# q and k of a two-block vision tower in fp32, in slots of 32 columns, with the scores of four heads a step on TensorE's row groups

## What was changed

q and k are no longer split. Block 1's scaled q and k and block 2's q and k go into fp32 slots of 32 columns, of which 16 hold values (17 with the maximum). One transpose turns four heads, so that head h of four lies on partitions 32h and up. Scores are fp32 matmuls over 16 or 17 rows, head h on the row group that starts at row 32h and into PSUM bank h of four; a step is four heads, and takes both pairs of banks before its first matmul. ScalarE makes all copies of turned q and k; VectorE adds the turned maxima to the slots' spare row. The bf16 split, its repeats and its remainders go. x has one buffer instead of two, loaded in halves, and the loop body is one iteration, not two; the orders of all engines change.

```diff
@@ -66,21 +62,21 @@
 
 ORDER = {
     "pe": """
-2t0 5a0 5a1 2t1 2t2 5a2 5a3 2t3 2t4 1p0 2t5 1p1 4t0 4t1 5e0 5a4 5a5 4t2 4t3 2a0 5e1 2a1 5g 2a2 4t4 4t5 2a3
-2e0 2a4 5n 2a5 4b0 3x 4b1 2e1 4b2 3g 5m 2g 4b3 4b4 5o 3d 4b5 2n 3q0 3v0 4u0 4u1 3q1 2m 3v1 0p 4u2 2o
+5a0 2t0 1p0 2t1 5a1 5e0 4t0 1p1 2t2 4t1 5a2 4t2 5e1 2a0 5g 2a1 2e0 2a2 5n 4b0 3x 2e1 4b1 3g 5m 2g 4b2 5o 3d 3q0
+3v0 2n 3q1 2m 3v1 4u0 4u1 2o 0p
 """.split(),
     "act": """
-2t0 5a0 5a1 2t2 5a2 5a3 2t4 1p0 1p1 4t0 5a4 5a5 4t2 2a0 2a1 5g 2a2 4t4 2a3 2a4 2a5 3x 3g 5m 2g 3d 1c 3q0 3v0
-4u0 4u1 3q1 2m 3v1 3c 4u2
+5a0 5a1 1p0 2t0 2t1 5a2 5a3 4t0 1p1 2t2 5a4 5a5 4t1 4t2 2a0 2a1 2a2 5g 2a3 2a4 2a5 3x 5m 3g 2g 3d 2m 3q0 3v0 3q1
+3v1
 """.split(),
     "vec": """
-2t1 2t3 2t5 4t1 1s 4t3 1f 4t5 3l 5n 4b0 4b1 4b2 3g 4b3 4b4 4b5 5o 4k 2n 0q 1w 0r 1z 0p 3w 2o 3z
+1s 1f 3l 5n 4b0 4b1 4b2 4b3 3g 4b4 4b5 0q 5o 2n 4k 0r 4u0 4u1 2o 0p
 """.split(),
     "pool": """
-2r 2v 5r 5v 4r 4v 1h 1y 3x 3y
+2r 5r 2v 5v 1h 4r 3x 4v
 """.split(),
     "sync": """
-0q 5o
+0q 0r 5o
 """.split(),
 }
...
@@ -159,22 +154,21 @@
         lower = sb("lower", [HALF, EXPERTS, EXPERTS])
 
 
-        x_rows = [sb(f"x_rows{k}", [ROWS, 2 * TOK, PATCH]) for k in range(2)]
+        x_rows = sb("x_rows", [ROWS, 2 * TOK, PATCH])
         row_sums = sb("row_sums", [ROWS, 2, TOK])
         pooled_rest = sb("pooled_rest", [128, TOK])
         pooled = sb("pooled", [128, TOK], BF16)
 
 
-        qk_flat = [sb(f"qk_flat{k}", [HALF, 2, 2, EMBED]) for k in range(2)]
-        qk_rest = [sb(f"qk_rest{k}", [HALF, 2, 2, EMBED]) for k in range(2)]
-        split = [sb(f"split{k}", [HALF, 2, 2, HEADS, PARTS * HD], BF16) for k in range(2)]
-        heads = [sb(f"heads{k}", [128, HEADS, 2, TOK], BF16) for k in range(2)]
-
-        raw = heads[1][:].rearrange("p h a t -> p (h a t)").bitcast(F32)
-        nat_qkv, nat_qkv2 = (raw[0:96, n * 6 * EMBED:(n + 1) * 6 * EMBED].rearrange("p (t c) -> p t c", t=6)
-                             for n in range(2))
-        nat_proj = heads[0][:].rearrange("p h a t -> p (h a t)").bitcast(F32)[0:96, 0:4 * EMBED].rearrange(
-            "p (k t c) -> p k t c", k=2, t=2)
+        qk_flat = sb("qk_flat", [HALF, 2, 2, EMBED])
+
+        qk_slots = [sb(f"qk_slots{k}", [HALF, 2, 2, HEADS, SLOT]) for k in range(2)]
+
+        qkT = [sb(f"qkT{k}", [128, QUADS, 2, TOK]) for k in range(2)]
+        max_slots = sb("max_slots", [HALF, 2, HEADS, SLOT])
+        nat_qkv = sb("nat_qkv", [96, 6, EMBED])
+        nat_qkv2 = sb("nat_qkv2", [96, 6, EMBED])
+        nat_proj = sb("nat_proj", [96, 2, 2, EMBED])
         values = [sb(f"values{k}", [128, 2, HEADS, 32]) for k in range(2)]
         probs = [sb(f"probs{k}", [128, 2, 4, 2 * TOK]) for k in range(2)]
 
...
         @block.sync
         def _(sp):
-            def load_x(b, odd):
-                for c in range(CHAN):
-                    dst = x_rows[odd][(c % CG) * PATCH:(c % CG + 1) * PATCH, (c // CG) * TOK:(c // CG + 1) * TOK, :]
+            def load_x(b, half):
+                for c in range(CG * half, CG * half + CG):
+                    dst = x_rows[(c % CG) * PATCH:(c % CG + 1) * PATCH, half * TOK:half * TOK + TOK, :]
                     sp.dma_start(dst.rearrange("p (i j) w -> p i (j w)", i=GRID),
-                                 x_dram[b, c]).then_inc(x_loaded[odd], 16)
+                                 x_dram[b, c]).then_inc(x_loaded[half], 16)
 
             sp.dma_start(cw_row[:], cw).then_inc(nat_loaded[0], 16)
-            sp.dma_start(nat_qkv, qkv1.rearrange("(t p) c -> p t c", p=96)).then_inc(nat_loaded[1], 16)
+            sp.dma_start(nat_qkv[:], qkv1.rearrange("(t p) c -> p t c", p=96)).then_inc(nat_loaded[1], 16)
             for k, w in enumerate((proj1, proj2)):
                 sp.dma_start(nat_proj[:, k], w.rearrange("(t p) c -> p t c", p=96)).then_inc(nat_loaded[2 + k], 16)
-            sp.dma_start(nat_qkv2, qkv2.rearrange("(t p) c -> p t c", p=96)).then_inc(nat_loaded[4], 16)
+            sp.dma_start(nat_qkv2[:], qkv2.rearrange("(t p) c -> p t c", p=96)).then_inc(nat_loaded[4], 16)
             sp.dma_start(nat_a[:], lora_a.rearrange("n r c -> (n r) c")).then_inc(nat_loaded[5], 16)
             sp.dma_start(nat_gate[:], gate).then_inc(nat_loaded[6], 16)
             for t in range(6):
                 sp.dma_start(nat_b[:, t], lora_b[:, 96 * t:96 * t + 96, :].rearrange("n p r -> p n r")
                              ).then_inc(nat_loaded[7], 16)
-            for b in range(2):
-                load_x(b, b)
+            for half in range(2):
+                load_x(0, half)
 
             sp.wait_ge(zeroed, 1)
             sp.dma_start(w_two[96:97, 1, 0:QK], bqkv2[0:QK].unsqueeze(0)).then_inc(nat_loaded[8], 16)
...
-            def steps(name, i, b, odd):
-                if name == "0q":
-
-                    if isinstance(b, int) and b + 1 >= BATCH:
-                        return
-                    sp.wait_ge(rows_summed, 2 * b)
-                    load_x(b + 1, 1 - odd)
+            def steps(name, i, b):
+                if name in ("0q", "0r"):
+                    half = int(name == "0r")
+                    sp.wait_ge(rows_summed, 2 * b - 1 + half)
+                    load_x(b, half)
                 if name == "5o":
                     sp.wait_ge(result_ready, b + 1)
                     sp.dma_start(out_dram[b], result[:]).then_inc(stored, 16)
 
-            iterations(sp, "sync", steps, first=STAGES + 1, last=BATCH - 2)
+            iterations(sp, "sync", steps)
             sp.wait_ge(stored, 16 * BATCH)
 
 
...
@@ -452,16 +427,12 @@
 
                     gp.wait_ge(rs1_ready, b + 1)
                     gp.wait_ge(qk1_copied, 2 * b + 2)
-                    flat = slots_of(0)[3]
-                    nc.gpsimd.tensor_tensor(flat, flat, rs1[:, 0:LN1].unsqueeze(2).to_broadcast([HALF, 4 * HEADS, HD]),
-                                            ALU.mult).then_inc(scaled, 1)
-                if part == "y":
-
-                    slots, q, kk, _, rest = slots_of(k)
-                    gp.wait_ge(mid_ready[k], b + 1)
-                    for rows, at in ((q, 2), (kk, 5)):
-                        nc.gpsimd.tensor_tensor(slots[:, rows, at], rest[:, rows], slots[:, rows, 1], ALU.subtract
-                                                ).then_inc(lo_ready[k], 1)
+                    gp.wait_ge(turned[0], QUADS * b)
+                    nc.gpsimd.tensor_tensor(
+                        qk_slots[0][:].rearrange("p a s h c -> p (a s h) c")[:, :, 0:HD],
+                        qk_flat[:].rearrange("p a s (h d) -> p (a s h) d", d=HD),
+                        rs1[:, 0:LN1].unsqueeze(2).to_broadcast([HALF, 4 * HEADS, HD]), ALU.mult).then_inc(scaled, 1)
+
             gp.wait_ge(zeroed, 1)
             gp.wait_ge(nat_loaded[8], 64)
             iterations(gp, "pool", steps)
...
@@ -485,13 +456,13 @@
                                ).then_inc(attended_ready[k], 1)
                 nc.scalar.copy(attended[k][:, 2, :], bank(A1)[:, 0:TOK]).then_inc(attended_ready[k], 1)
 
-            def copy_heads(k, b, u):
-                act.wait_ge(turned[k], PAIRS * b + u + 1)
-                heads_free(act, k, b, u)
-                nc.scalar.copy(heads[k][:, 2 * u:2 * u + 2].rearrange("p h a t -> p (h a t)"),
-                               bank(T0 + u % 2).bitcast(BF16)[:, 0:4 * TOK]).then_inc(heads_act[k], 1)
-
-            def steps(name, i, b, odd):
+            def copy_turned(k, b, g):
+                act.wait_ge(turned[k], QUADS * b + g + 1)
+                qkT_free(act, k, b, g)
+                nc.scalar.copy(qkT[k][:, g].rearrange("p a t -> p (a t)"), bank(T0 + g % 2)[:, 0:2 * TOK]
+                               ).then_inc(qkT_ready[k], 1)
+
...
                 if part == "p":
                     act.wait_ge(first_proj, 2 * b + n + 1)
-                    act.wait_ge(rest_ready[0], b)
-                    nc.scalar.copy(qk_flat[0][:, :, n], qk_bank).then_inc(qk1_copied, 1)
+                    act.wait_ge(scaled, b)
+                    nc.scalar.copy(qk_flat[:, :, n], qk_bank).then_inc(qk1_copied, 1)
                     nc.scalar.activation(qk_sq[:, :, n], qk_bank, ACT.Square).then_inc(squared, 1)
                     act.wait_ge(values1_ready, b)
                     act.wait_ge(h_kept_ready, b)
@@ -518,25 +489,15 @@
                     nc.scalar.copy(downT[:], bank(T0)[:, 0:TOK]).then_inc(downT_ready, 1)
                 if part == "q":
                     act.wait_ge(second_qk_done, 2 * b + n + 1)
-                    act.wait_ge(rest_ready[1], b)
-                    nc.scalar.copy(qk_flat[1][:, :, n], qk_bank).then_inc(qk2_copied, 1)
+                    act.wait_ge(turned[1], QUADS * b)
+                    nc.scalar.copy(qk_slots[1][:, :, n, :, 0:HD], qk_bank.rearrange("p a (h d) -> p a h d", d=HD)
+                                   ).then_inc(qk2_copied, 1)
                 if part == "v":
                     act.wait_ge(second_v_done, 2 * b + n + 1)
                     act.wait_ge(v_kept_ready, b)
```

(223 more changed lines are left out.)

## What the kernel has to compute

```python
pooled = x.reshape(B, C, n, 16, n, 16).sum(axis=(3, 5))          # x: 64 x 12 x 224 x 224, n = 14
h = einsum('bcij,ce->bije', pooled, channel_weights).reshape(B, 196, 192)
...
# block 1, on layernorm(h)
q, k, v = split(x @ qkv_weight.T)                                 # 12 heads of 16
q, k = layer_norm(q) * SCALE, layer_norm(k)
out = (softmax(q @ k.T) @ v) @ proj_weight.T
...
# block 2, on layernorm(h + out)
qkv = x @ W_qkv.T + b_qkv + sparse_out                            # sparse_out: top 2 of 8 low-rank experts
out = (softmax(q @ k.T * scale) @ v) @ W_proj.T + b_proj
```

## Baseline

| what | value |
|---|---|
| median of three runs | 2942.01 us (2911.89 to 2971.43) |
| the profiled execution | 2925.12 us, its span 2923.1 us |
| mean granted TensorE clock | 0.879 |
| TensorE matmul busy | 2389.6 us (82%) |
| VectorE busy | 2456.8 us (84%) |
| ScalarE busy | 1553.0 us (53%) |
| GpSimd busy | 703.8 us (24%) |
| chain that ended last | VectorE 58%, TensorE 27%, issue 10%, ScalarE 3% |

### One profiled run, no edit

One profiled execution on the slowest core, in us unless ns is written; L12 is line 12 of the kernel. 1 busy time (PEld: TensorE's weight loads), 2 busy tenths in 40 slices (PEclk: granted clock), 3 DMA queues, 4 the chain that ended last, 5 costly groups with the idle time before them and its releaser, 6 DMA issues.

```text
span 2923.1 us, 68267 instructions
## 1 busy us (share of the span) xinstructions
PE 2389.6 (82%) x23734; PEld 1829.9 (63%) x23734; DVE 2456.8 (84%) x5257; ACT 1553.0 (53%) x2689; POOL 703.8 (24%) x780
## 2 busy tenths in 40 slices
PE   2688888888888788888888888888688888888886
PEld 1466666666666566666666666666566666666665
DVE  7687988888888788888888898898788888888874
ACT  0355555455556455555555555556455455556553
POOL 1122222222222212222222222222212212222220
PEclk9898998899899799888998898899788898899898
DMA  9745446445536536546546545645546446536000
GB/s 125 81 52 69 53 54 68 57 50 68 63 45 67 71 38 68 60 47 68 61 50 64 65 51 60 69 47 60 59 48 68 57 50 68 63 44 68 5 5 7
DMA packets 204422, 166.30 MB, mean 57 GB/s; under 512 B 18006, under 2 KB 204366, under 8 KB 204366
## 3 DMA queue, kind: packets, MB, share of 16 engines
q1 hardware_dynamic: 204366, 165.49, 49.6%
HBM read 155.81 MB, written 9.63 MB: 57 GB/s over the span
## 4 chain that ended last, share of the span: by engine, by line
DVE 58%; PE 27%; issue 10%; ACT 3%; SPq 1%; DVEq 1%; DMA 0%; ACTq 0%
DVE row_sums L861 15%; DVE smax L1047 7%; PE psum L763 6%; PE psum L613 6%; DVE split L891 5%; DVE split L889 4%; PE psum L650 4%; PE psum L635 4%; DVE x L1012 3%; PE psum L664 3%; DVE heads L897 2%; DVE qk_rest L880 2%; PE psum L738 2%; DVE nt L916 1%; DVE nt L917 1%
## 5 line engine op out<-in xcount | busy, mean ns | idle before, releaser
L635 PE MATMUL psum<-heads 128*98 128x196 bf16 x4608 | 618.9, 270 | 42.7 <-issue 16.9
L479 ACT ACTIVATE probs<-psum 98x784 f32<-98x784 f32 x768 | 612.6, 844 | 76.9 <-PE psum L635 71.6
L463 POOL TENSOR_TENSOR split<-qk_rest,split 98x384 bf16<-98x384 f32 x256 | 234.2, 935 | 1438.5 <-DVE split L882 1438.5
L635 PEld LDWEIGHTS psum<-heads 128*98 128x98 bf16 x4608 | 444.5, 136 | 209.8 <-issue 139.1
L613 PE MATMUL psum<-ident,split 98*128 98x98 bf16 x6144 | 435.3, 234 | 156.4 <-DVE heads L897 131.1
L613 PEld LDWEIGHTS psum<-ident,split 98*128 98x128 bf16 x6144 | 387.9, 114 | 228.2 <-DVE heads L897 164.8
L491 ACT COPY heads<-psum 128x784 bf16<-128x784 bf16 x384 | 318.8, 830 | 318.6 <-PE psum L613 318.6
L861 DVE TENSOR_REDUCE row_sums<-x_rows 96x196 f32<-96x3136 f32 x128 | 436.0, 3407 | 0.0
L897 DVE COPY heads<-psum 128x784 bf16<-128x784 bf16 x384 | 216.6, 564 | 233.3 <-PE psum L613 218.4
L1047 DVE TENSOR_REDUCE smax<-psum 98x4 f32<-98x784 f32 x384 | 360.8, 968 | 29.9 <-PE psum L635 29.5
L650 PE MATMUL psum<-probs,values 128*32 128x196 f32 x6144 | 352.0, 348 | 3.5 <-issue 2.8
(11 more groups left out here) (141 smaller groups left out, 3360.0 us busy)
## 6 DMA issues: line engine op xcount, KB each, us to landing
x_rows<-in_x_dram SPq DMA_DIRECT2D x768, 196.0 KB, 10.2
out_dram<-result SPq DMA_DIRECT2D x64, 147.0 KB
heads<-n_L_attn_qkv_weight_dram SPq DMA_DIRECT2D x1, 432.0 KB, 4.0
heads<-in_L_ffn_W_qkv_dram SPq DMA_DIRECT2D x1, 432.0 KB, 5.8
nat_b<-in_L_ffn_B_lora_dram SPq DMA_DIRECT2D x6, 48.0 KB, 4.3
heads<-_L_attn_proj_weight_dram SPq DMA_DIRECT2D x1, 144.0 KB, 4.1
heads<-in_L_ffn_W_proj_dram SPq DMA_DIRECT2D x1, 144.0 KB, 4.2
nat_a<-in_L_ffn_A_dram SPq DMA_DIRECT2D x1, 96.0 KB, 5.6
```

What stands on the lines that cost most here:

```text
L479: nc.scalar.activation(probs[k][0:HALF, g % 2, 2 * (p % 2):2 * (p % 2) + 2, :], src, ACT.Exp, scale=SCALE).then_inc(exped[k], 1)
L635: mm = nc.tensor.matmul(bank(S0 + 2 * (p % 2) + h)[0:HALF, s * TOK:s * TOK + TOK], hd[:, lhs, s * HALF:s * HALF + HALF], hd[:, 1 - lhs, :] ...
```

## Expected

The prediction took a closed round through several engines as the bound: 20.4 plus 21.8 us gives 42.2 against 44.1, 1.9 us saved in each of 64 images, about 120 us: 2820 us, in 8 of 10 cases 2640 to 3100.

## Timing with the edit

Change in run time: +9.0%.

The changed kernel takes 3194.47 us (median of four runs, 3179.67 to 3195.86; a fifth run on record took 3213.47) against 2940.17 us of the kernel before: 1.090 times as long, 95% interval 1.082 to 1.099. The forecast was 2820 us.

The account below looks back on a forecast made before the run.

Parts of the forecast that it names:

- The round of an iteration: One iteration as a closed round through several engines, from block 2's first maximum to the next: 42.2 us against 44.1.
- second leg: From block 2's next scores to its first maximum, ScalarE's twelve exps with copies between: about 21.8 us, before 19.5.
- The price of a step of four heads: Scores of four heads in fp32 on TensorE, priced like the attention matmuls: 1.0 us, with 0.2 of handover.
- the leg through both blocks' scores: From block 2's next scores to its first maximum: 19.5 us before, about 21.8 forecast.
- The other leg: VectorE's work from block 2's first maximum to its next scores: 24.6 us before, about 20.4 forecast.
- The way to the other side: Strongest way to a slower kernel: fp32 row groups do not overlap, 2.6 us a step; slower by over 2%: 0.28.
- slow case: Eight score matmuls of a step run one after another: 53 us an iteration, about 3500 us in all.
- The lower clock: TensorE's granted clock falls in the new gaps and slows the kernel; no size or chance of its own.
- Gaps: ScalarE and VectorE stop while TensorE writes all four banks: some five times an iteration, 6 us added.

## Looking back

### Why the prediction was wrong

The changed kernel is slower, 3194 against 2940 us, because TensorE's granted clock stays at 1.2 GHz through seven of an iteration's nine steps of scores: 0.693 in the mean against 0.879. It stays there because the new score matmuls use 16 or 17 of the 32 rows of each row group. With all 32 rows used, the rows added holding zeros or adding zero, the clock was 0.954 and the kernel took 2704 us, 491 us less, by that edit alone.

- **The round of an iteration: right in its sum, partly by luck.** The prediction took an iteration as a closed round of two legs: 20.4 us from the first maximum of block 2 to the next scores of block 2, with some 7 us of bf16 splitting taken off VectorE, and 21.8 us from there back (its terms, 19.5 less 4 plus 6, give 21.5). With all 32 rows used these legs measured 18.85 and 21.68 us, 40.5 us together where 42.2 were forecast. The terms fit less well: in the second leg ScalarE's exps stood still for scores for 3.6 us in five gaps behind the first exps, where 6 had been taken. And the gain of that run, 9% (2704 against 2965 us of the kernel before on that chip) where 4% was forecast, holds a share of a higher clock, 0.954 against 0.868, that no run separates from the work removed.
- **The price of a step of four heads: right at full clock, and there alone.** It was taken as 1.0 us from attention matmuls that had run at full clock. It measured 0.92 us at 2.4 GHz and 1.64 us at 1.2 GHz, where seven of nine steps ran. This is the step that failed: a price read at one clock was carried to a stretch whose clock the change itself alters. At the low clock the leg through both blocks' scores took 26.9 us, not 21.8, and the attention matmuls beside the scores went from 0.87 to 1.53 us. The other leg took 20.6 us, so the iteration rose from 44.1 to 47.5 us. 64 times the 3.4 us of this iteration is 220 of the 254 us lost. Other iterations lose a little more: from its first row sum to its last the changed kernel takes 2960.6 us against 2714.0, so 247 us are lost inside the loop.
- **The way to the other side: the wrong one was priced.** The prediction put its slow case, 3500 us, on row groups that do not overlap. They do: the eight fp32 matmuls take 0.92 us on row groups and 2.9 us one after another over all 128 rows (the prediction took 2.6). The lower clock was named in one short sentence, as an effect of gaps, and given no time.
- **Gaps: part of it.** The clock falls behind two pauses of about 1 us at the start of the iteration. With these filled by matmuls that nothing reads, it fell some 11 us later in the iteration, by other pauses (0.82 and 1.33 us) between steps of scores, and the kernel took 3059 us, 4% less than the changed kernel. With 32 rows and all pauses left as they were, a fall behind the first two was over after 3 us, and the later ones brought none. So in this kernel the pauses time the fall, and the rows in use decide how soon the clock comes back.

What the runs leave open is how the rows and the pauses add up to a fall, and how many rows would be enough: only 16 or 17, 32 and 128 were tried. Whether the one x buffer or the one-iteration loop costs anything is open too; neither was tried alone. The runs with 32 rows, with the pauses filled and over 128 rows were single executions on one chip, on which no run of the changed kernel itself is on record.

### What to carry to other kernels

A matmul price holds for the clock at which it was read: before carrying it over, look at the granted clock of the stretch where it will stand, and ask what the change does to TensorE's work there. If the granted clock is half while TensorE's row of the profile is full, look at how many of the array's rows the matmuls use, and try more. Where operands lie in padded slots, try to contract over the whole slot: with zeros in the padding it cost no time here (0.92 us a step either way at full clock) and was worth 491 us.

### What the runs showed of the hardware

- A matmul that is marked busy does not by itself keep the clock up. With 16 or 17 of every 32 rows in use TensorE ran window after window of 2 us without a gap at 1.2 GHz; with 32 of 32 the clock was full in windows with 0.77 us of matmuls. The rows added held zeros on at least one side, so they brought no products of their own.
- Two small VectorE operations grew beside GpSimd's. In the changed kernel the pooling's cast and subtraction, which the first pause waits for, fall together with GpSimd's tensor operations:

```profile
1518.82 0.83 POOL L419 TENSOR_TENSOR residual<-residual,nothing 98x384 f32<-98x384 f32 x1
...
1519.21 0.55 DVE L822 CAST pooled<-pooled_rest 64x196 bf16<-64x196 f32 x1
...
1519.60 0.85 POOL L397 TENSOR_TENSOR values<-hv,rs 98x384 f32<-98x384 f32 x1
...
1519.80 0.87 DVE L823 TENSOR_TENSOR pooled<-pooled_rest,pooled 32x196 bf16<-32x196 f32 x1
```

  Before, with no GpSimd work beside them, the same two took 0.26 and 0.36 us. The 0.8 us by which they grew is most of the 0.95 us pause. In the changed kernel itself the three subtractions that ran with no GpSimd work beside them took 0.36 us, and the other 61 took 0.87. The Trainium skill, page "Advanced Engine Details and Errata", section "Mode Summary", says that VectorE's second port is shared with GpSimd, and that GpSimd instructions and VectorE's two-port ones block each other. The longer times beside GpSimd agree with that. Whether the two operations ran in such a mode no run shows, and none moved the GpSimd work to prove the cause.
